# Edge gathers of a GNN layer, each group's made to wait for the landing of the group before

## The edit

GpSimd fills three slots (EARLY) and waits until all banks of the node terms are done on TensorE. From then on the gathers of group v are issued only when all those of group v-1 have landed: in the first filling from slot 4 on, and in every refill up to group 389. The tail keeps its old waits. The work of all engines, the slots and the transfers stay the same.

```diff
+    EARLY = 3
...
             for g in range(S):
+                if g == EARLY:
+                    pool.wait_ge(s_node, len(BANKS))
+                    pool.nop(nofuse=True)
+                if g > EARLY:
+                    pool.wait_ge(s_xg[g - 1], rows_landed(0, g - 1))
                 fill(0, g, tiles_of(g))
...
                 def refill(k, v, tiles):
 
+                    pool.wait_ge(s_xg[(v - 1) % S], rows_landed(k, v - 1))
                     pool.wait_ge(s_in_T, done(k, v - S))
                     pool.nop(nofuse=True)
                     fill(k, v, tiles)
```

## The program it belongs to

```python
m_in = jnp.concatenate([x[src], x[dst], edge_attr], axis=-1)
h = jax.nn.silu(m_in @ W1 + b1)
messages = jax.nn.silu(h @ W2 + b2)
agg = jax.ops.segment_sum(messages, dst, num_segments=x.shape[0])
node_in = jnp.concatenate([x, agg], axis=-1)
update = jax.nn.silu(node_in @ W3 + b3)
x = layernorm(x + update)
```

## Baseline

| | before |
|---|---|
| time, median of 3 | 3504.32 us (3503.77 to 3504.69) |
| profiled execution: its time, span | 3504.08 us, 3502.3 us |
| TensorE (PE) busy | 3341.2 us, 95% |
| VectorE (DVE) busy | 2788.9 us, 80% |
| GpSimd (POOL) busy | 2625.1 us, 75%, 2785 instructions |
| ScalarE (ACT) busy | 1059.3 us, 30% |
| granted TensorE clock, mean; from 50 to 100 us; from 3400 to 3503 us | 0.992; 0.83; 0.83 |
| DMA share, 0 to 50 us, 1500 to 1600 us | 0.96, 0.24 |

### Its profile

One profiled execution on the slowest core, in us unless ns is written; L12 is line 12 of the kernel. 1 busy time (PEld: TensorE's weight loads), 2 busy tenths in 40 slices (PEclk: granted clock), 3 DMA queues, 4 the chain that ended last, 5 costly groups with the idle time before them and its releaser, 6 DMA issues. The chain is left out here.

```text
span 3502.3 us, 55765 instructions
## 1 busy us (share of the span) xinstructions
PE 3341.2 (95%) x19180; PEld 2577.2 (74%) x19180; DVE 2788.9 (80%) x4834; ACT 1059.3 (30%) x1714; POOL 2625.1 (75%) x2785
## 2 busy tenths in 40 slices
PE   5999999999999999999999999999999999999996
PEld 3777777777777777777777777777777777777774
DVE  5788888888888788878778787788877888787786
ACT  3322233322333232232322323223232322323223
POOL 7777777777777777777777777777777777777775
PEclk9999999999999999999999999999999999999998
DMA  7112121221212122122221222112221221222211
GB/s 178 36 36 47 35 42 35 44 40 35 49 35 43 35 42 42 35 42 42 38 40 36 48 37 42 35 35 49 35 42 35 42 42 36 42 42 38 39 29 30
DMA packets 323693, 149.52 MB, mean 43 GB/s; under 512 B 213054, under 2 KB 278623, under 8 KB 323414
## 3 DMA queue, kind: packets, MB, share of 16 engines
q0 software_dynamic: 88800, 91.11, 14.7%
q1 hardware_dynamic: 232774, 54.48, 7.3%
q10 hardware_dynamic: 1840, 0.34, 0.1%
HBM read 136.09 MB, written 9.62 MB: 42 GB/s over the span
## 5 line engine op out<-in xcount | busy, mean ns | idle before, releaser
L519 POOL DMA_INDIRECT edge_in<-in_x_dram,src_i x2775 | 2623.9, 946 | 847.6 <-issue 822.7
L1117 PE MATMUL pick_ps<-parts,rows_T 128*128 128x512 f32 (+1 forms) x9100 | 2141.4, 390 | 21.9 <-DVE kept L880 11.6
L1117 PEld LDWEIGHTS pick_ps<-parts,rows_T 128*128 128x128 f32 x9100 | 1629.9, 188 | 386.1 <-issue 19.3
L618 ACT ACTIVATE z_ps<-z_ps,zero_col 128x512 f32<-128x512 f32 x391 | 258.9, 662 | 2207.6 <-DVE z_ps L811 2207.6
L811 DVE TENSOR_TENSOR z_ps<-z_ps,b_rep 128x512 f32<-128x512 f32 x391 | 273.4, 699 | 539.8 <-PE z_ps L1078 539.5
L1055 PEld LDWEIGHTS in_ps<-ident,edge_in 128*128 128x128 f32 x3128 | 338.1, 142 | 403.5 <-issue 315.3
L1055 PE MATMUL in_ps<-ident,edge_in 128*128 128x128 f32 x3128 | 426.6, 280 | 78.2 <-DMA edge_in<-in_x_dram,src_i 52.3
L610 ACT COPY in_T<-in_ps 128x1024 f32<-128x1024 f32 x391 | 396.2, 1013 | 151.1 <-PE in_ps L1055 146.8
L1078 PEld LDWEIGHTS z_ps<-w_bd,h_T 128*128 128x128 f32 x3128 | 409.3, 193 | 42.5 <-DVE pair L834 11.4
L1078 PE MATMUL z_ps<-w_bd,h_T 128*128 128x128 f32 x3128 | 417.2, 277 | 9.4 <-DVE pair L834 9.4
L1072 PE MATMUL z_ps<-in_T,w_in 128*64 128x512 f32 x782 | 407.7, 603 | 1.2 <-ACT in_T L610 1.2
(11 more groups left out here) (104 smaller groups left out, 1127.0 us busy)
## 6 DMA issues: line engine op xcount, KB each, us to landing
edge_in<-in_x_dram,src_i POOLq DMA_INDIRECT x2775
ea<-in_edge_attr_dram SPq DMA_DIRECT2D x48, 512.0 KB, 4.5
w_in<-node_terms SPq DMA_DIRECT2D x391, 12.0 KB
node_terms<-h_T SPq DMA_DIRECT2D x12, 256.0 KB, 2.5
node_terms<-lot_T SPq DMA_DIRECT2D x12, 256.0 KB, 2.4
y<-in_x_dram SPq DMA_DIRECT2D x15, 192.0 KB, 2.9
term<-node_terms SPq DMA_DIRECT2D x15, 192.0 KB
out_dram<-y SPq DMA_DIRECT2D x15, 192.0 KB
```

The costliest lines, as they stand in the source:

```text
L519: pool.indirect_dma_start(out=edge_in[:, to_slot, t, XS], out_offset=None, in_=x[:, :], in_offset=bass.IndirectOffsetOnAxis(ap=indices[:, ...
L1117: last = nc.tensor.matmul(pick_ps[at % PICK_BANKS][:, 0:(b - a) * H], rows_T[:, n % ROW_SETS, c, :], parts[:, j, a:b, :].rearrange("p k f ...
```

## Timing with the edit

New time over old: 1.2468, so slower.

The kernel became slower: 4368.13 us median of 8 runs (4366.19 to 4370.82) against 3503.76 us (8 runs), ratio 1.2468, 95% interval [1.2454, 1.2481]. That is 864 us more; 626 us more were forecast, and the time lies above the range. The profiled execution took 4363.02 us, with a span of 4360.9 us and a mean granted TensorE clock of 0.938.

The account below looks back on a forecast made before the run. GpSimd's gathers were taken to bound the kernel; about 42 us at the start plus 525 to 641 us over 386 waits made 567 to 683 us, so 4071 to 4187 us. Forecast 4130 us, range 4060 to 4220 us.

Parts of the forecast that it names:

- GpSimd bounds the kernel, and its pauses go to the end undiminished: Whole kernel: 2775 gathers run one every 1.25 us without a pause, so a GpSimd pause moves the end by its length.
- A halt of about 42 us at the start: Start: 24 gathers are through at 34 us, the node terms' last matmul starts at 75.3 us; GpSimd stands still between.
- If it must wait as TensorE did, a group loses 2.61 - 1.25 = 1.36 us, and 1.66 us if the 0.30 us of issue come after the wait: Slots 4 to 11 and refills of groups 12 to 389: 386 landing waits add 525 to 641 us together.
- The strongest way to another outcome: Before each gather: 0.30 us (822.7 us in all) is queue back-pressure; draining gives it back, ending near 3450 us; faster 0.02.
- A slower TensorE clock as an addition: Every group: TensorE, now idle in each, might get a slower clock, adding to the forecast time; no size given.
- Landings held up by the loads of edge attributes, as an addition: Landing waits: a gather's landing delayed by edge attribute loads would add to the pauses; no size given.

## Looking back

### Why the prediction was wrong: the direction held, the price of one pause was too small

**Main cause.** GpSimd issues gathers without a break and sets the end of the kernel. The change makes it wait for a landing ahead of almost every group, and each such pause moves the end by its own length: its idle time before gathers grew by 860.9 us and the span by 858.6 us. It is the landing that it waits for, not TensorE: in all 378 refills the instruction that carries the wait ran 24 or 25 ns behind the landing. With the refills' landing wait taken out and the rest of the change kept, the kernel took 3562.04 us, against 4368.13 us. So the 378 refill waits bring some 806 us, and the start brings the rest.

**GpSimd bounds the kernel, and its pauses go to the end undiminished: right.** In the changed kernel and four variants, which drop or move the waits, the span grew by GpSimd's added time within 2 us, from 37 to 859 us, with 29 to 32 us of tail behind the last gather in each.

**A halt of about 42 us at the start: right.** The idle time there was 38.8 us instead of the usual 0.30 us. The node terms' last matmul started at 71.7 us instead of 75.3 us; the prediction had allowed for some gain there.

**"If it must wait as TensorE did, a group loses 2.61 - 1.25 = 1.36 us, and 1.66 us if the 0.30 us of issue come after the wait": this step failed.** The mechanism was right; the size was not. 2.61 us was the time from the last gather's start to TensorE's reaction. The landing part of it held: 2.445 us median after, 2.453 us before. But GpSimd is not released as TensorE is, which starts 0.246 us (median) behind a landing. In a refill the wait sits on an empty instruction (a nop) ahead of the gather, and from landing to gather 0.786 us pass; in 49 refills it is 1.72 us. With mean landing 2.474 us, mean landing to gather 0.916 us and the pace of 1.248 us, a refill's pause is 2.142 us, times 378 = 810 us, where the prediction had 1.36 to 1.66 us. The profiled spans with and without the refills' waits differ by 809.5 us.

What showed it: with the same wait carried by the first gather itself, the gather starts 0.259 us behind the landing, and the kernel took 4154.62 us, 213.5 us less, inside the range that had been forecast. The nop and its wait cost nothing by themselves: with every landing wait set one group further back, the kernel took 3548.15 us, and the idle time at the waits was the usual 0.30 us. There, too, each nop stood until its landing (it ran 24 or 25 ns behind it), but five to seven earlier gathers had still to start, while in the changed kernel none had. The cost appears only when GpSimd has no gather left to start. GpSimd's instructions are taken up well ahead: in the kernel before, a refill's nop ran with 12 gathers still to start, 15.3 us before its group. The reading that fits is that this running ahead includes a gather's preparation, and that a nop that waits holds it up, while a gather that carries the wait itself has been prepared; the traces show the running ahead and the sizes, not what the 0.53 us between the two cases consist of.

**The strongest way to another outcome, that the 0.30 us before each gather is back-pressure of a queue that would ease when drained: wrong.** In the changed kernel the queue drains at every group, and the idle time before the 2387 gathers that wait for nothing is still 0.305 us each. With one gather of the next group issued ahead of the wait, so that the queue does not empty, the kernel took 3834.92 us, near the 3834 us that 2.445 + 0.786 - 2 x 1.248 us for each refill had given.

**A slower TensorE clock as an addition: it came, and cost nothing.** The mean granted clock fell from 0.992 to 0.938 and TensorE's busy time rose from 3341.2 to 3549.4 us; but TensorE waits 732.5 us for gathered rows, and no refill waited for TensorE.

**Landings held up by the loads of edge attributes, as an addition: hardly there.** Mean and median landing differ by 0.029 us in the refills, some 11 us over 378.

The Trainium skill, page "DMA: Bandwidth & Descriptors", section "Anatomy of one DMA — SWDGE (gpsimd) path", puts a fixed cost of about 2.0 us on a DMA issued by GpSimd, most of it completion latency, whatever the size. By it, an estimate for a gather's 32 KB is 2.08 us; the trace has 2.445 us from the gather's start to the landing, 0.94 us of that the gather's own span on GpSimd. The same section says that the issuing sequencer, not the DMA engines, waits on semaphores; the traces agree, since GpSimd's next gather starts only after the landing, 0.26 or 0.79 us later.

**Open.** Why 49 refills, always the same groups (25, 30, 40, 50, 55 and so on), start later by 0.93 us with the wait on the nop and by 0.64 us with it on the gather. In them, too, the nop ran 24 or 25 ns behind the landing, so the extra time lies between nop and gather. They come to some 46 us of the 864 us, and are invisible where GpSimd does not stand still. This was not pursued.

### What to carry to other kernels

Where an engine that only issues transfers sets the end, as here, a wait on its own last transfer costs the landing less one step of its pace, plus the time to start again, at every group. One group further back the same wait was free here, although it stood still as well: five to seven issued gathers covered it. So ask how much issued work the engine still has when a wait ends, and not only whether something is waited for. Size the restart from rows of the engine that waits: another engine's reaction to the same landing was 0.5 us too quick a model. Where a wait must leave the engine empty, it was 0.53 us cheaper here on the transfer itself than on an empty instruction ahead of it.

### What the runs showed of the hardware

A gather that carries its wait starts 0.259 us after the landing; behind a waiting nop it is 0.786 us, though a nop whose wait ends while five or more gathers have still to start adds nothing to the 0.30 us between gathers. A nop runs ahead of gathers that precede it in the program: in the kernel before with 12 of them still to start, 15.3 us ahead of its group. The gathers' landing time was the same with gathers back to back (2.453 us median) and with the queue drained at every group (2.445 us). In the crowded start it was longer: in the kernel before, with a DMA share of 0.96 from 0 to 50 us, the last gathers of the first two groups landed 8.1 and 4.7 us after their start.

In the changed kernel TensorE's granted clock fell in mid-loop, where TensorE still worked in every group. Its mean was 0.94 of full speed from 1500 to 2500 us, a mix of its levels of 1.2 and 2.4 GHz, where the kernel before had 1.00 (busy us of PE, PEld, DVE, ACT, POOL, then clock, DMA share, GB/s), after:

```profile
1500.00:2500.00 1000.00, 826.91 (x4475) 643.14 (x4477) 642.94 (x1106) 240.71 (x385) 609.02 (x644) 0.94 0.17 32
```

Eight transposes took 1.94 us in a stretch at the lower level, which began while TensorE waited 3.32 us for rows, and 1.06 us at 1500.35 us, at the higher level behind a wait of 1.34 us:

```profile
1534.12 1.94 PE L1062 MATMUL in_ps<-ident,edge_in 128*128 128x128 f32 x8 [3.32 <-DMA edge_in<-in_x_dram,src_i]
```

The two stretches, in the columns above (the last but two is the clock):

```profile
1500.30:1501.50 1.20, 1.15 (x11) 1.18 (x12) 1.13 (x4) 0.05 (x1) 0.61 (x1) 1.00 0.05 10
1532.90:1539.70 6.80, 5.58 (x19) 4.83 (x20) 3.31 (x6) 1.21 (x2) 3.77 (x4) 0.50 0.12 19
```
